# Two halves of a decayed attention set one more tile apart

**Profile.** How to read it: one execution, slowest core, us unless ns; L and a number is a source line. 1 busy time by engine, 2 the same in 40 slices (tenths; PEclk the granted TensorE clock), 3 DMA queues, 4 the chain that set the end, 5 groups by cost and what they waited for, 6 DMA issues and landing times.

```text
span 4795.0 us, 87756 instructions
## 1 busy us (share of the span) xinstructions
PE 4434.6 (92%) x32596; PEld 3115.7 (65%) x32643; DVE 3241.5 (68%) x6057; ACT 2078.8 (43%) x4422; POOL 1522.6 (32%) x3073
## 2 busy tenths in 40 slices
PE   8998998899989988888699999999997999999898
PEld 6776887455546677777366666666664666666666
DVE  5667227788878688888555555555554677666698
ACT  4544113355544333333355555555543444444343
POOL 1111004434412233333344444444432323333222
PEclk9999999899999999999899999999998999999999
DMA  1013003444420200000000000000001000000000
GB/s 45 2 28 91 1 1 71 102 91 91 91 60 1 75 8 8 8 8 8 31 1 1 1 1 1 1 1 1 1 1 57 9 10 8 9 8 7 3 16 18
DMA packets 118790, 117.08 MB, mean 24 GB/s; under 512 B 22688, under 2 KB 110560, under 8 KB 113248
## 3 DMA queue, kind: packets, MB, share of 16 engines
q1 hardware_dynamic: 116656, 108.45, 8.8%
q10 hardware_dynamic: 1712, 3.02, 0.2%
HBM read 93.85 MB, written 16.78 MB: 23 GB/s over the span
## 4 chain that ended last, share of the span: by engine, by line
PE 78%; DVE 14%; issue 4%; ACT 3%; POOL 1%; DMA 1%; SPq 0%; ACTq 0%; POOLq 0%; DVEq 0%
PE banks L2491 14%; PE banks L2888 6%; PE banks L1303 5%; PE banks L2741 5%; PE banks L3105 4%; PE banks L1966 4%; PE banks L789 4%; PE banks L1286 3%; PE banks L1179 2%; PE banks L2005 2%; PE banks L2557 2%; PE banks L818 2%; PE banks L2974 2%; PE banks L3074 1%; PE banks L2657 1%
## 5 line engine op out<-in xcount | busy, mean ns | idle before, releaser
L301 POOL TENSOR_TENSOR var_eps<-mean_var,ln_eps 128x1 f32<-128x1 f32 x384 | 79.3, 206 | 1017.7 <-DVE mean_var L297 938.6
L1343 ACT ACTIVATE exps<-banks 128x512 f32<-128x512 f32 x512 | 284.7, 595 | 218.3 <-PE banks L1286 218.2
L1191 DVE TENSOR_REDUCE neg_max<-banks 128x4 f32<-128x1024 f32 x256 | 309.4, 1210 | 86.3 <-PE banks L1179 86.1
L2512 ACT ACTIVATE squares<-banks 128x512 f32<-128x512 f32 x256 | 152.9, 597 | 440.5 <-PE banks L2491 440.5
L2545 DVE TENSOR_TENSOR q_normed<-banks,factors 128x512 f32<-128x512 f32 x256 | 176.3, 689 | 229.3 <-POOL factors L2535 229.3
L2929 ACT ACTIVATE squares<-q_normed 128x512 f32<-128x512 f32 x160 | 100.8, 630 | 402.6 <-DVE q_normed L2919 402.6
L1966 PE MATMUL banks<-yT,w_swiglu 128*128 128x128 f32 x2048 | 267.8, 291 | 1.5 <-ACT yT L1950 1.3
L2535 POOL TENSOR_TENSOR factors<-mean_squares,minus_half 128x4 f32<-128x4 f32 x256 | 258.5, 1010 | 21.5 <-POOL mean_squares L2531 0.3
L1966 PEld LDWEIGHTS banks<-yT,w_swiglu 128*128 128x128 f32 x2048 | 260.7, 207 | 3.7 <-ACT yT L1950 1.5
L2491 PE MATMUL banks<-wq,x_turned 128*128 128x512 f32 x512 | 248.8, 608 | 3.2 <-ACT x_turned L2471 1.9
L2741 PE MATMUL banks<-w_proj,yT 128*128 128x256 f32 x1024 | 242.2, 380 | 3.4 <-ACT yT L2724 3.3
(11 more groups left out here) (379 smaller groups left out, 11083.2 us busy)
## 6 DMA issues: line engine op xcount, KB each, us to landing
contextT<-in_ctxT SPq DMA_DIRECT2D x96, 128.0 KB, 2.5
parts_context<-parts SPq DMA_DIRECT2D x96, 64.0 KB, 2.5
parts_x<-parts SPq DMA_DIRECT2D x96, 64.0 KB, 2.0
stack<-parts_context SPq DMA_DIRECT2D x32, 192.0 KB
stack<-parts_x SPq DMA_DIRECT2D x32, 192.0 KB
stack<-in_c_fill SPq DMA_DIRECT2D x8, 640.0 KB, 14.8
context<-in_ctx SPq DMA_DIRECT2D x64, 64.0 KB, 2.2
context<-in_ctx SPq DMA_DIRECT2D x32, 128.0 KB, 2.3
```

The costliest lines, as they stand in the source:

```text
L1191: v.tensor_reduce(self.mx[s][:, :, 2 * i:2 * i + 2].rearrange("p h g -> p g h"), self.bM[i % 2].rearrange("p g (h c) -> p g h c", h=DH), A ...
L1343: self.nc.scalar.activation(self.e[n % 8][:], self.bE[self.slot(t, n) % 2].rearrange("p (l c) -> p l c", l=DH), ACT.Exp, scale=self.TOK ** ...
```

**Starting point.**

- median of 3 runs: 4793.36 us (4789.65 to 4793.59)
- profiled execution, its own time: 4796.86 us
- span of its profile: 4795.0 us
- busy, whole span: PE, DVE, ACT, POOL: 92%, 68%, 43%, 32%
- DecayedAttention, first to last decay: 1687.9 to 2294.6 us, 32 tiles
- window 1800 to 2000 us: PE, DVE, ACT, POOL busy: 174.54, 165.00, 74.08, 74.77 us
- granted TensorE clock in that window: 0.93 of full speed

**Reference program.**

```python
def _L2_xattn_ref(B, T, C, w, u, k, v):
    def _wkv(w, u, k, v):
        Bn, Tn, Cn = k.shape
        def step(carry, kv_t):
            p, q, o = carry
            kt, vt = kv_t
            no = jnp.maximum(o, u + kt)
            A = jnp.exp(o - no)
            E = jnp.exp(u + kt - no)
            y = (A * p + E * vt) / (A * q + E)
            no2 = jnp.maximum(w + o, kt)
            A2 = jnp.exp(w + o - no2)
            E2 = jnp.exp(kt - no2)
            return ((A2 * p + E2 * vt, A2 * q + E2, no2), y)
        ...
    return _wkv(w, u, k, v)
...
x = _layernorm(x + _L2_attn_ref(x, L2_attn_w_qkv, L2_attn_w_swiglu, L2_attn_w_out), axis=-1)
x = _layernorm(x + _L2_xattn_ref(64, 64, 256, L2_xattn_w, L2_xattn_u, x, ctx_2048), axis=-1)
```

**Change tried.** The buffers for decays, key weights, weighted values, weights of the present token and their product with the values exist twice and alternate by tile, with the waits on their readers one tile looser. The second half of DecayedAttention (sums, reciprocal, numerator, turning of y, statistics, scaling) lags one more tile. Most of its pieces keep their tick of the period: turn_y_pe 4, stats_dve 5, tail_shift_pool 5, scale_act 6, y_dve(2) 3. Two do not: y_dve(0) moves from tick 7 to tick 4, behind args_dve(0), and y_dve(1) from tick 0 to tick 7. turn_x_pe waits for the scaled x of three tiles back in place of two.

```diff
-        self.a2, self.b2, self.ev2 = wk("decay", [P, R, T1]), wk("key_weight", [P, R, T1]), wk("weighted", [P, R, T1])
-        self.ae = wk("now_weights", [P, 2, R, SEQ])
+        self.a2, self.b2, self.ev2 = ([wk(f"{name}{s}", [P, R, T1]) for s in (0, 1)] for name in ("decay", "key_weight", "weighted"))
+        self.ae = [wk(f"now_weights{s}", [P, 2, R, SEQ]) for s in (0, 1)]
...
@@ turn_x_pe
-        if begun(t - 2):
-            pe.wait_ge(self.x_new.sem, self.x_new.all(t - 2))
+        if begun(t - 3):
+            pe.wait_ge(self.x_new.sem, self.x_new.all(t - 3))
...
@@ exp_act
-        if begun(t - 1):
-            act.wait_ge(self.ys.sem, self.ys.all(t - 1))
-            act.wait_ge(self.pv.sem, self.pv.all(t - 1))
+        if begun(t - 2):
+            act.wait_ge(self.ys.sem, self.ys.all(t - 2))
+            act.wait_ge(self.pv.sem, self.pv.all(t - 2))
...
@@ values_pool
-        if begun(t - 1):
-            pool.wait_ge(self.ys.sem, self.ys.all(t - 1))
...
+        if begun(t - 2):
+            pool.wait_ge(self.ys.sem, self.ys.all(t - 2))
...
@@ turn_y_pe
-        pe.wait_ge(self.xT_ready.sem, self.xT_ready.all(Tile(min(t.index + 1, self.NT - 1))))
+        pe.wait_ge(self.xT_ready.sem, self.xT_ready.all(Tile(min(t.index + 2, self.NT - 1))))
...
@@ programs
-            "pe": [(at, self.turn_x_pe), (at + 13, self.turn_y_pe)],
-            "act": [(at, self.turn_x_act), (at + 7, self.exp_act), (at + 15, self.scale_act)],
-            "dve": [(at + 14, self.stats_dve)] + [(at + 5 + i, self.args_dve(i)) for i in range(2)] +
-                   [(at + 8, self.y_dve(0)), (at + 9, self.y_dve(1)), (at + 12, self.y_dve(2))],
-            "pool": [(at + 8, self.values_pool), (at + 14, self.tail_shift_pool)],
+            "pe": [(at, self.turn_x_pe), (at + 21, self.turn_y_pe)],
+            "act": [(at, self.turn_x_act), (at + 7, self.exp_act), (at + 23, self.scale_act)],
+            "dve": [(at + 22, self.stats_dve)] + [(at + 5 + i, self.args_dve(i)) for i in range(2)] +
+                   [(at + 13, self.y_dve(0)), (at + 16, self.y_dve(1)), (at + 20, self.y_dve(2))],
+            "pool": [(at + 8, self.values_pool), (at + 22, self.tail_shift_pool)],
```

More of the change, by code:

```diff
@@ L2058, in __init__ @@
         self.k2 = [wk(f"key_arg{s}", [P, R, SEQ]) for s in (0, 1)]
-        self.a2, self.b2, self.ev2 = wk("decay", [P, R, T1]), wk("key_weight", [P, R, T1]), wk("weighted", [P, R, T1])
-        self.ae = wk("now_weights", [P, 2, R, SEQ])
+        self.a2, self.b2, self.ev2 = ([wk(f"{name}{s}", [P, R, T1]) for s in (0, 1)] for name in ("decay", "key_weight", "weighted"))
+        self.ae = [wk(f"now_weights{s}", [P, 2, R, SEQ]) for s in (0, 1)]
         self.pb, self.qb = wk("numerator", [P, R, T1]), wk("denominator", [P, R, T1])
-        self.ev, self.ap, self.aq = wk("e_v", [P, R, SEQ]), wk("a_p", [P, R, SEQ]), wk("a_q", [P, R, SEQ])
+        self.ev = [wk(f"e_v{s}", [P, R, SEQ]) for s in (0, 1)]
+        self.ap, self.aq = wk("a_p", [P, R, SEQ]), wk("a_q", [P, R, SEQ])
         self.num, self.den, self.rden = wk("num", [P, R, SEQ]), wk("den", [P, R, SEQ]), wk("rden", [P, R, SEQ])
@@ L2070, in __init__ @@
         self.ys = st("o_ready", 8)
-        self.zeroed = p.once("zeroed", 8); self.set_up = p.once("set_up", 4)
+        self.zeroed = p.once("zeroed", 11); self.set_up = p.once("set_up", 4)
     def setup_pool(self, pool):
-        fill = [(t[:], self.NEG) for t in (self.wseq, *self.kb)] + [(t[:], 0.0) for t in (self.a2, self.b2, self.ev2, self.pb, self.qb)]
+        fill = [(t[:], self.NEG) for t in (self.wseq, *self.kb)] + [(t[:], 0.0) for t in (*self.a2, *self.b2, *self.ev2, self.pb, self.qb)]
         for t, value in fill:
@@ L2139, in exp_act @@
         act.wait_ge(self.args.sem, self.args.all(t))
-        if begun(t - 1):
-            act.wait_ge(self.ys.sem, self.ys.all(t - 1))
-            act.wait_ge(self.pv.sem, self.pv.all(t - 1))
+        if begun(t - 2):
+            act.wait_ge(self.ys.sem, self.ys.all(t - 2))
+            act.wait_ge(self.pv.sem, self.pv.all(t - 2))
         for h in range(DH):
             at = slice(2 * h, 2 * h + 2)
-            ac.activation(self.a2[:, at, 1:], self.d2[s][:, at, :], ACT.Exp, bias=self.w[:, h:h + 1]).then_inc(self.exped.sem, 1)
-        ac.activation(self.b2[:, :, 1:], self.k2[s][:], ACT.Exp).then_inc(self.exped.sem, 1)
-        ac.activation(self.ae[:], self.dd[s][:], ACT.Exp).then_inc(self.exped.sem, 1)
+            ac.activation(self.a2[s][:, at, 1:], self.d2[s][:, at, :], ACT.Exp, bias=self.w[:, h:h + 1]).then_inc(self.exped.sem, 1)
+        ac.activation(self.b2[s][:, :, 1:], self.k2[s][:], ACT.Exp).then_inc(self.exped.sem, 1)
+        ac.activation(self.ae[s][:], self.dd[s][:], ACT.Exp).then_inc(self.exped.sem, 1)
     def values_pool(self, pool, t, s):
@@ L2152, in values_pool @@
         pool.wait_ge(self.v_loaded.sem(t), self.v_loaded.all(t))
-        if begun(t - 1):
-            pool.wait_ge(self.ys.sem, self.ys.all(t - 1))
-        pool.tensor_tensor(self.ev2[:, :, 1:], self.b2[:, :, 1:], self.vb[s][:], ALU.mult).then_inc(self.pv.sem, 1)
-        pool.tensor_tensor(self.ev[:], self.ae[:, 1], self.vb[s][:], ALU.mult).then_inc(self.pv.sem, 1)
+        if begun(t - 2):
+            pool.wait_ge(self.ys.sem, self.ys.all(t - 2))
+        pool.tensor_tensor(self.ev2[s][:, :, 1:], self.b2[s][:, :, 1:], self.vb[s][:], ALU.mult).then_inc(self.pv.sem, 1)
+        pool.tensor_tensor(self.ev[s][:], self.ae[s][:, 1], self.vb[s][:], ALU.mult).then_inc(self.pv.sem, 1)
     def y_dve(self, part):
@@ L2164, in go @@
                 dve.wait_ge(self.exped.sem, self.exped.all(t))
-                link(v.tensor_tensor_scan(flat(self.qb), flat(self.a2), flat(self.b2), 0.0, ALU.mult, ALU.add))
-                link(v.tensor_tensor(self.aq[:], self.ae[:, 0], self.qb[:, :, 0:SEQ], ALU.mult))
-                link(v.tensor_tensor(self.den[:], self.aq[:], self.ae[:, 1], ALU.add))
+                link(v.tensor_tensor_scan(flat(self.qb), flat(self.a2[s]), flat(self.b2[s]), 0.0, ALU.mult, ALU.add))
+                link(v.tensor_tensor(self.aq[:], self.ae[s][:, 0], self.qb[:, :, 0:SEQ], ALU.mult))
+                link(v.tensor_tensor(self.den[:], self.aq[:], self.ae[s][:, 1], ALU.add))
             elif part == 1:
@@ L2173, in go @@
                 dve.wait_ge(self.pv.sem, self.pv.all(t))
-                link(v.tensor_tensor_scan(flat(self.pb), flat(self.a2), flat(self.ev2), 0.0, ALU.mult, ALU.add))
-                link(v.tensor_tensor(self.ap[:], self.ae[:, 0], self.pb[:, :, 0:SEQ], ALU.mult))
-                link(v.tensor_tensor(self.num[:], self.ap[:], self.ev[:], ALU.add))
+                link(v.tensor_tensor_scan(flat(self.pb), flat(self.a2[s]), flat(self.ev2[s]), 0.0, ALU.mult, ALU.add))
+                link(v.tensor_tensor(self.ap[:], self.ae[s][:, 0], self.pb[:, :, 0:SEQ], ALU.mult))
+                link(v.tensor_tensor(self.num[:], self.ap[:], self.ev[s][:], ALU.add))
                 if begun(t - 2):
```

**After the run.** Faster: a run takes 0.53% less time than it did.

The changed kernel took 4766.56 us (median of 5 runs, 4764.1 to 4771.39) against 4793.36 us (4789.65 to 4795.28) for the kernel before. The ratio is 0.9947 with a 95% interval of 0.9932 to 0.9961: 0.5% faster.

A forecast was written before the change was run, and what follows sets the result against it. TensorE was taken to set the pace, about 20.2 us a tile, with one 2.32 us hole waiting for bank 7. Slips of 19 us plus about 4 us at the section's end gave 4816 us, range 4799 to 4838 us (8 in 10).

The forecast's parts named there:

- 23 us slower: Whole kernel: 19 us of slips over 31 periods plus about 4 us at the section's end, giving 4816 us.
- The looser wait and the second copies release nothing: Turning of x and exponentials: the wait points at the same scaling, and old buffers did not hold the exponentials; no gain.
- The arguments of the exponentials and the turning of x slip by 0.6 us a period: y_dve(0) in tick 4 delays the last argument; exponentials, scaling and turning of x slip 0.6 us each period.
- gate_pe(2) by about 1 us: TensorE's gate_pe(2) starts about 1 us late, but inside the 2.32 us hole before the turning of x.
- this slip, over 31 periods, sets the sum (19 us slower): Steady periods of the section: the 0.6 us slip in each of 31 periods makes 19 us.
- The rival, that the standstill cut in two leaves the clock up: TensorE behind the hole: clock stays up, 1.3 us a period returns, about 4776 us; faster by over 0.2%: chance 0.10.
- 1.3 us a period: The rival's gain on the 16 gate matmuls behind the hole, which took 3.12 us where others took 1.78.
- 4776 us: Kernel time, approximately, if the hole cut in two leaves TensorE's clock up.
- The drain costs about 4 us: End of the section: one tile more has its second half to do with nothing beside it, about 4 us.

**Why the prediction was wrong.**

The kernel got 26.8 us faster (4793.36 to 4766.56 us) where 23 us slower was forecast. The main cause is TensorE's clock; the lag of one tile more and the second copies gave the smaller part. Before, TensorE stood still for 2.32 us once in each period (the work of one tile), and behind 21 of 27 such standstills its granted clock fell to 0.50. In the changed kernel three VectorE instructions, moved ahead of the gate, break that standstill into 0.98 and 1.72 us with 16 matmul records between them. The clock stays at 1.00 and the period falls from 20.15 to 19.13 us. With only those instructions put behind the arguments of the exponentials again, the standstill of 2.32 us, the clock of 0.93 and a period of 20.16 us returned, and the kernel took 4785.75 us. With 8 unread matmuls put into that standstill as well, the clock went to 1.00, the period to 18.53 us and the time to 4753.40 us.

How much is the clock's: the section of the two stages went from 635.7 to 608.6 us by the change. With the three instructions put back it took 623.9 us. So 15.2 of the 27.1 us hang on their place, by which the clock holds, and 11.8 us came with lag and copies while the clock still fell. The medians agree in kind, with 19.2 us on their place. With both moved VectorE pieces put back into their old ticks, the section says the same (623.7 us), but the median lies only 8.8 us above the changed kernel's (4775.31 us), so the clock's share is less sure in the medians than in the section.

Point by point:

- **The looser wait and the second copies release nothing: right for the steady period, wrong for the section.** With both kept and the moved VectorE pieces put back, the period was 20.17 us. But that kernel's section was 12.0 us shorter than before, 6.5 us of it in the first periods; the prediction put this at nothing.
- **The arguments of the exponentials and the turning of x slip by 0.6 us a period, and gate_pe(2) by about 1 us: right.** The way from gate_pe(1) to the next turning of x grew by 0.61 us; the exponentials waited 0.51 us for their arguments. TensorE waited 0.98 us for the gate ahead of gate_pe(2).
- **That this slip, over 31 periods, sets the sum (19 us slower): wrong. This is the step that failed.** The prediction counted TensorE's work behind the standstill as fixed, although the trace showed it at two speeds, 3.12 and 1.78 us for 16 gate matmuls, and although the prediction itself found that the standstill would be cut in two. Where the clock had fallen, it gave back 1.64 us a period, against the 0.61 us; over the 26 middle periods together the change came to 24.0 us less.
- **The rival, that the standstill cut in two leaves the clock up, with a chance of 0.10, was the case that came.** Its size was too small: 1.3 us a period counted only the gate matmuls. CumulativeAttention's turning of x and the running sum behind them ran at the low clock too, which makes 1.64 us. Its 4776 us is 9 us above what was measured. With 1.64 us in 31 periods its sum would give 4765 us, but that this lies near 4766.56 us would be luck: the clock had not fallen in every period, and the 12 us of lag and copies are in no term of it.
- **The drain costs about 4 us: right in kind**, 3.0 us from CumulativeAttention's last scaling to the end.
- **Not seen: a reduction of the next section.** part_max, a piece of it that already runs inside this one, takes 2.30 us of VectorE in three periods. Before, those periods took 20.97 us, 0.8 us over the others; after, the reduction does not lengthen its period. With the clock held up by unread matmuls in the kernel before, each of them cost 4.0 us (2.2 us of waiting for y, the rest in matmuls at the low clock behind it), and 0.3 us once the second half ran a tile later. The longer lag lets the section absorb a late VectorE. In the change itself this is worth about 2.5 us (3 x 0.82).

The Trainium skill, "TensorE: Matmul & The Clock Gate", section "What's actually happening", says that the clock gate has two states, half and full rate, and is set by how busy TensorE has lately been. The trace agrees on the two levels: windows of 2 us that lie inside one level read 0.50 or 1.00, and those that hold a change read between them, as 0.76 and 0.88 behind the standstill. The same page, section "Why this matters for your kernels", advises against idle gaps above about 3 us between bursts of matmuls. Here a gap of 2.32 us made the clock fall in most periods, so the measurement decides: shorter gaps than the page's cost the clock too.

What stays open: why 0.98 and 1.72 us with matmuls between keep the clock up while 2.32 us mostly does not; only that it is so was shown, by the changed kernel and by the kernel before with 1.6 us of unread VectorE work. That kernel took 4786.39 us, only 4.3 us less than the kernel before; 8.6 us of the rest are three periods in which the reduction made TensorE wait for y, and what is left was not traced. Nor was it shown why the two kernels with sections of 623.7 and 623.9 us, which differ in the ticks of the moved VectorE pieces, differ by 10 us in their medians. A part may be that a section is read from one execution: the first one's profiled execution took 4781.07 us, its slowest and 5.8 us above its median, the second one's 4782.96 us, its fastest.

**What to carry to other kernels.**

Count TensorE's matmuls at the clock that they run at, and ask of every change what it does to the standstill ahead of them: a delay that only splits a standstill can be worth more than it costs, here 1.64 against 0.61 us in a period whose clock had fallen. By itself it need not be worth much: the same delay made by unread work, in the kernel before, gained 4.3 us in all. Where matmuls of one shape take two durations in a trace, look at the windows of granted clock before summing, and give the clock a chance of its own in the forecast. If a standstill cannot be removed, unread matmuls that fit inside it are a cheap test of what the clock costs; too many (3.57 us into 2.32 us) push back the work behind them and can eat the gain.

**What the runs showed of the hardware.**

- The same standstill does not always make the clock fall. In the kernel with y_dve(0) behind the arguments, the one that begins at 1978.90 was followed by gate matmuls at full speed, the one at 2037.71, of the same length, was not (2.98 us for the 16 records of 1.79 us):

```profile
1978.90 2.32 issue
1981.22 0.41 PE banks L2102 x2
1981.63 1.79 PE banks L1966 x16
```

  In the kernel before, the clock stayed at 1.00 through a standstill of 2.32 us and one of 2.24 us in one period (windows of 1866 to 1884 us), and fell behind 21 of 27.

- More time at a standstill can go with a higher clock. The changed kernel stands for 2.70 us a period and reads 1.00; before, it stood for 2.32 us and read 0.93 on average.
- VectorE and GpSimd slow each other. Before, the product and the sum behind the scan in y_dve(0) (below: products) ran beside GpSimd's two and took 725 and 834 ns, GpSimd's 1126 and 906 ns; apart, in the changed kernel, they take 424 ns each and GpSimd's 681 and 722 ns. The Trainium skill, "GPSIMD Engine Reference", section "Specifications", says that GpSimd shares its SBUF interfaces with VectorE and contends with instructions that read two SBUF inputs; these do, and the trace agrees. It moved the steady period by nothing that shows: 20.15 us with the contention, 20.16 us without.
